# TensorE runs experts 1 to 6 from a loop, and the one-hot rows are compared in 16-bit pairs

## The edit

TensorE's experts 1 to 6 become a loop of three iterations with two experts each; the other engines keep their straight-line code. In the loop the matmuls of `slots` read `digits` at an address from a register, the PSUM place of a pair depends on its parity only, and two semaphore counts are moved so that loop waits are of one form. VectorE's table of positions `pos_b` holds each position twice, and each one-hot row is compared in pairs whose last dimension is two adjacent 16-bit elements: two instructions for a pair of experts in place of one.

```diff
-        pos_b = sb("pos_b", [P, TILES, E], BF16)
+        pos_b = sb("pos_b", [P, TILES, E, 2], BF16)
...
+        def pair_place(q):
+            return 8 if q == 1 else 16 + 8 * (q % 2)
...
+            act.sem_inc(eo_made, EO_AHEAD)
             turn_x(Step(0, 0))
...
-            link(ve.scalar_tensor_tensor(flat(pos_b[:]), flat(gef[:, 1]), -float(HC), flat(pos[:]), ALU.mult, ALU.add))
+            twice = lambda ap: flat(ap).unsqueeze(2).to_broadcast([P, TILES * E, 2])
+            link(ve.scalar_tensor_tensor(pos_b[:].rearrange("p t e x -> p (t e) x"), twice(gef[:, 1]), -float(HC), twice(pos[:]),
+                                         ALU.mult, ALU.add))
...
-                a = pos_b[:, :, 2 * q:2 * q + 2].unsqueeze(3).to_broadcast([P, TILES, 2, HC])
-                ve.tensor_tensor(onehot[q % 2], a, iota, ALU.is_equal).then_inc(hot_made, 1)
+                for x in range(2):
+                    ve.tensor_tensor(two(onehot[q % 2][:, :, x, :]), place_of(2 * q + x), iota, ALU.is_equal).then_inc(hot_made, 1)
...
-                ve.tensor_tensor(onehot[0][:, :, e, :], a, iota_b[:].unsqueeze(1).to_broadcast([P, TILES, HC]),
-                                 ALU.is_equal).then_inc(hot0_made, 1)
+                ve.tensor_tensor(two(onehot[0][:, :, e, :]), place_of(e), iota, ALU.is_equal).then_inc(hot0_made, 1)
...
-                for e in (2 * q, 2 * q + 1):
+                lo = pair_place(1 if first else 2 + b)
+                for x in range(2):
                     for t in range(TILES):
-                        last = pe.matmul(ps_slot[0:HC, 4 * e:4 * e + 4], onehot[q % 2][:, t, e % 2, :], digits[:, t, e, :],
+                        last = pe.matmul(ps_slot[0:HC, lo + 4 * x:lo + 4 * x + 4], onehot[b][:, t, x, :],
+                                         digits[:, t, bass.ds(s.times(2, 2 + x), 1), :].rearrange("p e k -> p (e k)"),
                                          start=(t == 0), stop=(t == TILES - 1))
...
-            for e in range(FOUND_LATE):
-                expert(Step(0, e), e == 0, False, E // 2 - FOUND_LATE + e)
+            expert(Step(0, 0), True, False, find=True)
+            with pe.Fori(0, (FOUND_LATE - 1) // 2) as i:
+                expert(Step(i, 1, finds=True), False, False, find=True)
+                expert(Step(i, 2, finds=True), False, False, find=True)
             pe.wait_ge(slots_made, E // 2 - 1)
             with pe.Fori(0, (E - 1 - FOUND_LATE) // 2) as i:
```

More of the change, by code:

```diff
@@ L68, with in_halves @@
 FOUND_LATE = 7
-def in_halves(n):
-    return (0,) if isinstance(n, int) and n < FOUND_LATE else (0, 1)
+EO_AHEAD = 2
+def in_halves(s):
+    return (0,) if s.finds else (0, 1)
 def halved(n):
-    return sum(len(in_halves(k)) for k in range(n))
+    return sum(len(in_halves(Step(0, k))) for k in range(n))
 COL_LN1W, COL_LN1B, COL_LN2W, COL_LN2B, COL_FCB = 0, 2, 4, 6, 8
@@ L106, with __init__ @@
 class Step:
-    def __init__(self, i, c):
+    def __init__(self, i, c, finds=None):
         self.i, self.c, self.par = i, c, c % 2
+        self.finds = isinstance(i, int) and i * 2 + c < FOUND_LATE if finds is None else finds
     @property
@@ L120, in off @@
     def off(self, k):
-        return Step(self.i, self.c + k)
+        return Step(self.i, self.c + k, None if isinstance(self.i, int) else self.finds)
     def times(self, per, plus):
@@ L383, in halves_by @@
                 return halved(s.n) + i
-            return s.times(len(in_halves(None)), halved(FOUND_LATE) - len(in_halves(None)) * FOUND_LATE + i)
+            if s.finds:
+                return s.times(1, i)
+            return s.times(len(in_halves(s)), halved(FOUND_LATE) - len(in_halves(s)) * FOUND_LATE + i)
         block = ctx.enter_context(nc.Block())
@@ L605, in scatter @@
                 gp.wait_ge(place_made, s.times(1, 1))
-                gp.wait_ge(eo_made, s.times(2, 1 + k))
+                gp.wait_ge(eo_made, s.times(2, EO_AHEAD + 1 + k))
                 if not (isinstance(s.n, int) and s.n == 0):
@@ L924, in halve_down @@
             def halve_down(s, p):
-                if p in in_halves(s.n):
+                if p in in_halves(s):
                     if p == 0:
                         act.wait_ge(dn_in[s.par], s.half * 16 + 16)
-                    i = in_halves(s.n).index(p)
+                    i = in_halves(s).index(p)
                     act.sem_inc(a_passed, 1)
@@ L1281, in _, with place_of @@
             last.then_inc(digits_made, 1)
-            iota = iota_b[:].unsqueeze(1).unsqueeze(1).to_broadcast([P, TILES, 2, HC])
+            two = lambda ap: ap.rearrange("p t (c x) -> p t c x", x=2)
+            iota = two(iota_b[:].unsqueeze(1)).to_broadcast([P, TILES, HC // 2, 2])
+            def place_of(e):
+                return pos_b[:, :, e, :].unsqueeze(2).to_broadcast([P, TILES, HC // 2, 2])
             def hot(q):
@@ L1289, in hot @@
                     ve.wait_ge(slots_done, q - 2)
-                a = pos_b[:, :, 2 * q:2 * q + 2].unsqueeze(3).to_broadcast([P, TILES, 2, HC])
-                ve.tensor_tensor(onehot[q % 2], a, iota, ALU.is_equal).then_inc(hot_made, 1)
+                for x in range(2):
+                    ve.tensor_tensor(two(onehot[q % 2][:, :, x, :]), place_of(2 * q + x), iota, ALU.is_equal).then_inc(hot_made, 1)
             def hot0(e):
-                a = pos_b[:, :, e:e + 1].to_broadcast([P, TILES, HC])
-                ve.tensor_tensor(onehot[0][:, :, e, :], a, iota_b[:].unsqueeze(1).to_broadcast([P, TILES, HC]),
-                                 ALU.is_equal).then_inc(hot0_made, 1)
+                ve.tensor_tensor(two(onehot[0][:, :, e, :]), place_of(e), iota, ALU.is_equal).then_inc(hot0_made, 1)
             def token0(e):
@@ L1310, in tokens @@
                 f = slotf[:, 2 * q:2 * q + 2, :]
-                ve.tensor_copy(f.rearrange("p e k -> p (e k)"), ps_slot[0:HC, 8 * q:8 * q + 8]).then_inc(slots_made, 1)
+                lo = pair_place(q)
+                ve.tensor_copy(f.rearrange("p e k -> p (e k)"), ps_slot[0:HC, lo:lo + 8]).then_inc(slots_made, 1)
                 ve.wait_ge(slots_made, q)
@@ L1340, in hidden @@
                 ve.scalar_tensor_tensor(hexT[:, 2 * p:2 * p + 2, :].rearrange("p m c -> p (m c)"), ps_up[p % 2][:, 0:2 * C],
-                                        (HSPLIT if p in in_halves(s.n) else DSCALE) / SPLIT ** 2, gel[p % 2],
+                                        (HSPLIT if p in in_halves(s) else DSCALE) / SPLIT ** 2, gel[p % 2],
                                         ALU.mult, ALU.mult).then_inc(ehid_made, 1)
@@ L1346, in take_weight @@
                 if not (isinstance(s.n, int) and s.n < 2):
-                    ve.wait_ge(eo_made, s.times(2, -2))
+                    ve.wait_ge(eo_made, s.times(2, EO_AHEAD - 2))
                 ve.wait_ge(row_in[s.par], s.half * 32 + 32)
@@ L1729, in slots0, with slots @@
                 last.then_inc(slot0_done, 1)
-            def slots(q):
-                pe.wait_ge(hot_made, q)
+            def slots(s):
+                first, b = isinstance(s.n, int), (s.c + 1) % 2
+                pe.wait_ge(hot_made, s.times(2, 2))
                 pe.wait_ge(slot0_made, 2)
-                if q >= 2:
-                    pe.wait_ge(slots_made, q - 1)
-                for e in (2 * q, 2 * q + 1):
+                if not first:
+                    pe.wait_ge(slots_made, s.times(1, 0))
+                lo = pair_place(1 if first else 2 + b)
+                for x in range(2):
                     for t in range(TILES):
-                        last = pe.matmul(ps_slot[0:HC, 4 * e:4 * e + 4], onehot[q % 2][:, t, e % 2, :], digits[:, t, e, :],
+                        last = pe.matmul(ps_slot[0:HC, lo + 4 * x:lo + 4 * x + 4], onehot[b][:, t, x, :],
+                                         digits[:, t, bass.ds(s.times(2, 2 + x), 1), :].rearrange("p e k -> p (e k)"),
                                          start=(t == 0), stop=(t == TILES - 1))
@@ L1810, in turn_eo @@
                 if not (isinstance(s.n, int) and s.n == 0):
-                    pe.wait_ge(eo_made, s.times(2, 0))
+                    pe.wait_ge(eo_made, s.times(2, EO_AHEAD))
                 for b in range(2):
@@ L1815, in turn_eo, with expert @@
                 last.then_inc(e_turned, 1)
-            def expert(s, first, last, q=None):
+            def expert(s, first, last, find=False):
                 gate_up(s, 0)
@@ L1826, in expert @@
                     turn_eo(s.off(-1))
-                if q is not None:
+                if find:
                     pe.wait_ge(xhi_made, s.times(1, 1))
-                    slots(q)
+                    slots(s)
                 down(s, 0)
@@ L1832, in expert @@
                 if not last:
-                    if q is not None:
-                        pe.wait_ge(slots_made, q)
+                    if find:
+                        pe.wait_ge(slots_made, s.times(1, 1))
                     turn_x(s.off(1))
```

## What the kernel has to compute

```python
T = 32 * 37                                    # 1184 tokens, D = 256, I = 1024
scores = softmax(flat_x @ gate_w.T).T          # 16 x T
topk_weight, topk_idx = top_k(scores, 148)
xg = flat_x[topk_idx]                          # 16 x 148 x 256
h  = gelu(xg @ Wg.T) * (xg @ Wu.T)             # 16 x 148 x 1024
eo = (h @ Wd.T) * topk_weight[..., None]       # 16 x 148 x 256
out = zeros.at[topk_idx].add(eo) + shared(flat_x)
```

## Where the time went without the edit

| | |
|---|---|
| median of 3 runs | 449.52 us (448.12 to 449.75) |
| profiled execution, its own time | 450.27 us |
| profiled execution, span of the trace | 448.3 us |
| TensorE busy (matmul) | 417.7 us, 93% of the span |
| VectorE busy | 366.5 us, 82% |
| ScalarE busy | 290.7 us, 65% |
| GpSimd busy | 201.7 us, 45% |
| mean granted TensorE clock | 0.988 of full speed |
| instruction queues q8 and q14 | 26 packets with 0.43 MB, 16 with 0.13 MB |

### Its profile

One profiled execution on the slowest core, in us unless ns is written; L12 is line 12 of the kernel. 1 busy time (PEld: TensorE's weight loads), 2 busy tenths in 40 slices (PEclk: granted clock), 3 DMA queues, 4 the chain that ended last, 5 costly groups with the idle time before them and its releaser, 6 DMA issues. The chain is left out here.

```text
span 448.3 us, 11298 instructions
## 1 busy us (share of the span) xinstructions
PE 417.7 (93%) x4188; PEld 371.0 (83%) x4188; DVE 366.5 (82%) x600; ACT 290.7 (65%) x746; POOL 201.7 (45%) x238
## 2 busy tenths in 40 slices
PE   8799999999999989897999898999999999999980
PEld 4478888888898879786777798988999999999980
DVE  4899999999999999437997697878788888888830
ACT  3564587888789763577430365657668887778840
POOL 1337728746654211421541233444443666777222
PEclk9999999999999998999999999999999999999996
DMA  8810860000000000006102697888899999997411
GB/s 297 309 43 30 262 272 1 13 13 5 9 13 12 1 13 14 1 26 225 76 2 96 180 322 229 273 287 293 255 307 296 310 321 330 331 334 240 116 17 15
DMA packets 20486, 69.40 MB, mean 155 GB/s; under 512 B 4602, under 2 KB 11236, under 8 KB 14044
## 3 DMA queue, kind: packets, MB, share of 16 engines
q1 hardware_dynamic: 14252, 60.40, 38.2%
q0 software_dynamic: 4608, 5.41, 6.3%
q10 hardware_dynamic: 1584, 3.03, 1.8%
HBM read 63.50 MB, written 5.33 MB: 154 GB/s over the span
## 5 line engine op out<-in xcount | busy, mean ns | idle before, releaser
L599 POOL DMA_INDIRECT xg<-token_rows,slot_g x32 | 46.9, 1466 | 83.9 <-DVE slot_g L1317 57.7
L610 POOL DMA_INDIRECT out_rows<-scratch,slot_s x32 | 49.4, 1543 | 26.9 <-ACT scratch L946 18.7
L915 ACT ACTIVATE scratch<-bank 128x296 f32<-128x296 f32 x64 | 26.5, 414 | 48.7 <-PE bank L1778 44.6
L1778 PE MATMUL bank<-scratch,wsh_s 128*128 128x148 f16 x512 | 53.2, 227 | 1.1 <-issue 1.1
L1778 PE MATMUL bank<-scratch,wfc_s 128*128 128x148 f16 x512 | 52.6, 227 | 1.3 <-DVE scratch L1224 1.1
L1778 PE MATMUL bank<-scratch,wproj_s 128*128 128x148 f16 x256 | 50.6, 227 | 0.4 <-issue 0.4
L1803 PE MATMUL bank<-scratch,wex_s 128*128 128x148 f32 x312 | 47.9, 295 | 0.5 <-issue 0.3
L1174 DVE SCALAR_TENSOR_TENSOR wproj_s<-wex_s,wfc_s 128x512 f16<-128x512 f32 x64 | 42.1, 687 | 5.2 <-ACT wfc_s L813 3.9
L1340 DVE SCALAR_TENSOR_TENSOR scratch<-bank,scratch 128x296 f32<-128x296 f32 x64 | 29.6, 462 | 20.2 <-ACT scratch L915 19.1
L1063 DVE TENSOR_TENSOR scratch<-qk 128x2048 f32<-128x2048 f32 x20 | 45.1, 2291 | 0.5 <-PE bank L1532 0.4
L1068 DVE TENSOR_REDUCE qkt<-scratch 128x128 f32<-128x2048 f32 x20 | 44.7, 2276 | 0.0
(11 more groups left out here) (215 smaller groups left out, 1041.5 us busy)
## 6 DMA issues: line engine op xcount, KB each, us to landing
wex_s<-in_wex SPq DMA_DIRECT2D x48, 1024.0 KB, 5.4
patch_s<-in_patches SPq DMA_DIRECT2D x6, 384.0 KB, 3.2
token_rows<-y_s SPq DMA_DIRECT2D x10, 128.0 KB, 1.7
out_rows<-h_all SPq DMA_DIRECT2D x5, 256.0 KB
wex_s<-in_wfc ACTq DMA_DIRECT2D x2, 512.0 KB, 8.8
wproj_s<-in_wproj SPq DMA_DIRECT2D x1, 1024.0 KB, 7.5
wex_s<-in_wsh SPq DMA_DIRECT2D x1, 1024.0 KB, 7.1
wqkv_s<-in_wqkv ACTq DMA_DIRECT2D x1, 768.0 KB, 7.7
```

Source lines behind the costliest of these rows:

```text
L599: gp.indirect_dma_start(xg[s.par][:, k, :], None, rows, bass.IndirectOffsetOnAxis(slot_g[s.par][:, k:k + 1], 0))\
L610: gp.indirect_dma_start(out, bass.IndirectOffsetOnAxis(slot_s[s.par][:, k:k + 1], 0), eo[2 * s.par + k], None, compute_op=ALU.add).then_in ...
L1778: last = pe.matmul(dst[p % 2][:, x * C:(x + 1) * C], w16(s.par, a, piece)[:, lo:lo + P], x16[s.par][b][:, k, :], start=(n == 0), stop=(n = ...
```

## Forecast, written ahead of the run

TensorE, at full clock, was taken to bound the expert stage. Code fetch -2.1, compares -0.3 and register addresses +1.8 us summed to -0.6 us, so 448.9 us, range 445.7 to 452.5.

## Timing with the edit

Change in run time: +0.93%.

| | before | changed |
|---|---|---|
| median of 19 runs each, us | 449.75 | 453.96 |
| ratio to before, 95% interval | | 1.0093 (1.0069 to 1.0116) |
| profiled execution, its own time, us | 450.27 | 455.99 |
| span of the trace, us | 448.3 | 454.0 |
| first matmul of expert 0 (`gate_up`) starts, us | 252.5 | 255.7 |

The change makes the kernel slower by 0.9%, 3.1 to 5.2 us. The spans differ by 5.7 us, in two places: 3.2 us ahead of expert 0 and 2.7 us in the stretch from the first turn of an expert's output (`turn_eo`) to the eighth, which holds experts 1 to 6.

A forecast was written before the change was run, and what follows sets the result against it.

The forecast's parts named there:

- 2.1 us saved as the loop fetches its code once: TensorE's experts 3 to 6 in the loop: code no longer fetched, taking away gaps of 1.1 + 1.0 us.
- 0.3 us from faster compares: Ahead of the expert stage: two compares of 0.94 us each halve, shrinking TensorE's short waits by about 0.3 us together.
- 1.8 us lost to addresses from registers: Slot matmuls of six loop experts: 120 need an address worked out ahead, at 15 ns each, 1.8 us.
- below half its present spacing: Estimate of 15 ns for a slot matmul's register address, against the trace's 35 ns from matmul to matmul.
- The prediction's way to slower: Slot matmuls: each address takes several register instructions, 50 ns a matmul, 6.0 us over six experts, time 453.1 us.
- instruction fetch that falls behind: Reading of TensorE's idle gaps in experts 1, 3 and 4 (1.2, 1.1, 1.0 us), which a loop body fetched once avoids.
- the waits on registers in the later loop cost nothing visible: The later loop's register waits were said to cost nothing visible today, but to be spread out.
- The faster compares hardly lie on the path: VectorE's one-hot work hides behind TensorE, save two compares of 0.94 us ahead of the expert stage; about 0.3 us gained.
- Expert 1 keeps its gap: In the new loop experts 1 and 2 are still fetched, so expert 1 keeps its 1.2 us of idle time.

## Looking back

### Why the prediction was wrong

The forecast was 448.9 us, no change that counts, from three terms: 2.1 us saved as the loop fetches its code once, 0.3 us from faster compares, 1.8 us lost to addresses from registers. The kernel took 453.96 us against 449.75, a ratio of 1.0093 (1.0069 to 1.0116).

**Main cause: matmuls addressed from a register cost TensorE far more than forecast.** This is the step that failed. Each of the 120 small matmuls that find the experts' tokens in the loop (the slots, 20 in each of six experts) got a register instruction of its own to set its address. The forecast put this at 15 ns a matmul, "below half its present spacing". In the trace the register instructions come 124 ns apart, where the matmuls came 36 ns apart. TensorE's sequencer is 1.0 us ahead when a row begins and has spent that by the tenth matmul; the others wait for their addresses. So twenty took 1.85 us in place of 0.71 (the row of expert 2), 57 ns more for each. With the digits copied to a fixed place by VectorE, and the loop and the compares kept, the kernel took 448.68 us, ratio 0.9973 (0.9945 to 1.0001): 1.2% regained by that alone. TensorE's stretch of seven experts then took 84.0 us in place of 88.3, so the term forecast at 1.8 us was 4.3 us, 36 ns a matmul. With the fixed place for half of the matmuls the kernel took 450.51 us, and the stretch stood between the two, at 86.4 us. The prediction's way to slower (several register instructions for each address, 50 ns a matmul, 6.0 us, 453.1 us in all) named the right wait; that its time came so near is partly luck, as there is one such instruction a matmul, and the term measured 4.3 us. The error lay in taking the matmuls' spacing as a scale for an instruction of another kind. That the waits on registers in the later loop cost nothing visible was true (its experts take 10.70 us each with no idle time), but they stand apart, between matmuls that come 65 ns apart, and these addresses stand in a row of matmuls that came every 36 ns.

**TensorE's idle gaps of 1.1 and 1.0 us behind the slots of experts 3 and 4 went away, as forecast, but the reason given does not carry it.** They were read as instruction fetch that falls behind, which a loop, fetched once, would end. With the experts as straight-line code again and only the paired compares kept, the gaps behind expert 1 were gone although the code queue brought its packets as ever (448.52 us, ratio 0.9951, 0.9917 to 0.9985). With the loop and the old compare, 1.6 us of such gaps stood in experts 4 to 6 where that queue brought nothing. Loop and paired compares each save time alone (the loop with the old compare 447.76 us, ratio 0.9938, 0.9905 to 0.997; straight-line code with the old compare 451.63 us, 1.0016, 0.998 to 1.0052), and together, with the digits in a fixed place, they save no more than one of them (448.68 us). So in the change the loop earned nothing on top of the compares, and brought the register addresses with it.

**"The faster compares hardly lie on the path" was wrong.** The paired compares on VectorE were credited with 0.3 us ahead of the experts. There the time from the last turn of the search for the experts' tokens to the first expert matmul fell from 252.47 - 236.71 = 15.8 us to 255.69 - 240.41 = 15.3 us (15.8 in all four traces with the old compare, 15.3 in all four with the paired ones), so 0.5 us came where 0.3 was forecast. But in straight-line code the paired compares shorten the experts' stretch by 3.5 us (86.2 to 82.7 us), though VectorE, which runs them, is not the engine that sets the end.

**"Expert 1 keeps its gap" was right, but its reason is not shown:** its period in the changed kernel still has 14.05 - 13.25 = 0.8 us of idle time. The reason given was that its code is still fetched. With the loop and the old compare it was fetched too, and the period had 12.17 - 11.93 = 0.24 us.

What stays open: what holds TensorE in these gaps. In the kernel before they begin 2.6 to 3.4 us behind the first slot matmul, in the middle of a group that waits for nothing, and why a shorter compare on VectorE removes them no run here shows. It is not simply that the compare ends too late: in the first trace of the kernel before it ends 1.8 us ahead of the slots in experts 3 and 4, which have the gap, and 1.6 us ahead in expert 6, which has none. The two traces also account for only 2.7 - 0.5 = 2.2 us of the 4.2 us between the medians, once the spread of the start is set aside; the interval of the difference begins at 3.1 us, so at least 0.9 us have no place in these two traces.

### What to carry to other kernels

Before small matmuls in a tight row are given addresses from a register, let another engine with idle time copy what they read to a fixed place: here a copy of 0.17 us on VectorE replaced twenty address instructions, which had made the row 1.1 us longer on TensorE. A wait put down to "issue" names no cause: test whether it is the fetch of code by taking the fetch away, and by keeping it and changing something else. Two remedies for one gap did not add up here: the loop alone and the paired compares alone (448.52 us) each made the kernel about half a per cent faster. Each should be timed alone before both are put in.

### What the runs showed of the hardware

- An engine can be late without being idle in the profile: the changed kernel's loop experts are 12.63 us busy of 12.66, one microsecond longer than undisturbed ones, because the mean spacing of small matmuls grew from 36 to 93 ns under their own length of 175 ns.
- An address from a register holds the sequencer longer than a small matmul holds TensorE: 124 ns against 36. A lead of 1.0 us hides the first nine or so of a row; after them each matmul waits for its address.
- The price of an address need not fall where it arises. With ten register-addressed matmuls of twenty the row itself took 0.81 us in place of 0.71, and the stretch of experts 1 to 6 grew by 2.4 us all the same, part of it as issue gaps at later groups.
- A loop over two experts fetched its code once: 21 packets with 0.34 MB on TensorE's instruction queue in place of 26 with 0.43 MB, 16 KB each, and none from 290 to 350 us, the later rounds. Five packets less for four experts not fetched again make about 41 KB of code for two experts (an estimate). The Trainium skill, page "Runtime: NRT & Kernel Launch", section "Instruction fetch mechanics", says that code is brought in blocks of 16 KiB and that TensorE's instruction memory holds 128 KiB (a later sentence there has 32 KiB). The trace agrees in the size of a packet and with the larger figure, as a loop of about 41 KB was not fetched again.
